# Text attention put in another order, with two unread products of the identity ahead of each half's transposes

## The edit

On TensorE the weighing is split into its two key tiles, each ahead of a half's transposes; two products of the identity with itself, whose result nothing reads, stand ahead of each half's transposes and write to the bank that these fill; the transpose of the text keys and their weighing are done for each sample instead of for four. Eight mask products a half become two, from a wider copy of the mask that GpSimd makes early. The banks of `turned_tx` and `ctx_ps` change places. VectorE's work for the last image sample is split and moved to turns 2, 3 and 5 of the loop, and GpSimd's with it. Five unread products stand in the first turn of the image pipeline.

```diff
...
         TG = 4
-        turned_ps, turned_tx, ctx_ps = (b_pv[0], b_misc), b_proj, b_pv[1]
+        turned_ps, turned_tx, ctx_ps = (b_pv[0], b_misc), b_pv[1], b_proj
         one_slot = work[:, 0:2304].bitcast(BF16).rearrange("p (n s) -> p n s", n=TOP * TILES)
...
             sp.wait_ge(s_tpv, B)
-            sp.wait_ge(s_tpx, B // TG)
+            sp.wait_ge(s_tpx, B)
             load_w1(sp, W1_LATE)
...
                 final_scale(n)
-        def idle_products(n):
+        def idle_products(n, bk=b_score[3]):
             for i in range(n):
-                nc.tensor.matmul(b_score[3][:, 0:P], ident[:], ident[:], start=True, stop=True)
+                nc.tensor.matmul(bk[:, 0:P], ident[:], ident[:], start=True, stop=True)
         def tail_pe(pe):
...
             split_values(0)
+            for c in range(RG):
+                last = nc.gpsimd.tensor_copy(mask_t[:, 32 * c:32 * c + 32], mask_a)
+            last.then_inc(s_tm, 1)
             def rows_of_table():
...
                         src = probs[:, s, groups, keys]
+                        if keys.start and b >= 2:
+                            pool.wait_ge(s_tTx, b - 1)
                         last = nc.gpsimd.tensor_tensor(dst, src, rsum[:, s, groups, None].broadcast_to(list(src.shape)),
...
                     last.then_inc(s_tP, 1)
-            text_scale(0)
-            text_scale(1)
-            after_rstd(B - 1)
-            for b in range(2, B):
+            for b in range(B):
                 text_scale(b)
+                if b == 3:
+                    after_rstd(B - 1)
             after_rstd(B)
...
                 nc.scalar.activation(pt_txt[:, b % 2, 1, :], turned_ps[1][:], ACT.Copy).then_inc(s_tte[1], 1)
-            def text_keys_out(g):
-                act.wait_ge(s_tT, 2 * TG * (g + 1))
-                if g:
-                    act.wait_ge(s_tpx, g)
-                nc.scalar.activation(ptx, turned_tx[:], ACT.Copy).then_inc(s_ttx, 1)
+            def text_keys_out(b):
+                act.wait_ge(s_tTx, b + 1)
+                if b >= TG:
+                    act.wait_ge(s_tpx, b - TG + 1)
+                at = b % TG * P
+                nc.scalar.activation(ptx[:, at:at + P], turned_tx[:, at:at + P], ACT.Copy).then_inc(s_ttx, 1)
             def text_context(g):
-                act.wait_ge(s_tpx, g + 1)
+                act.wait_ge(s_tpx, TG * (g + 1))
                 src = ctx_ps[:].rearrange("p (b f a q) -> p f b a q", b=TG, f=2, a=2)
...
                     text_exp(b, 0)
+                if b == 3:
+                    text_keys_out(0)
+                if b >= 3:
+                    text_keys_out(b - 2)
+                if b < B:
                     text_exp(b, 1)
...
                     text_turned_out(b - 1)
-                if b and b % TG == 0:
-                    text_keys_out(b // TG - 1)
                 if b % TG == 1 and b > 1:
...
                 norm_stats([h_all[:, B * IT + i, :] for i in range(TT)], stats, mv).then_inc(s_mv, 1)
-            def after_attention(b):
+            def attention_sum(b):
                 dve.wait_ge(s_o, b + 1)
...
                 last.then_inc(s_att, 1)
-                dve.drain()
+            def attention_stats(b):
                 for i in range(IT):
...
                 last.then_inc(s_mv2, 1)
+            def after_attention(b):
+                attention_sum(b)
+                dve.drain()
+                attention_stats(b)
             def after_norm(b, dst):
...
                     text_turned_out(b - 1, 0)
+                if b == 2:
+                    attention_sum(B - 1)
+                if b == 3:
+                    attention_stats(B - 1)
                 if b < B:
...
                     text_turned_out(b - 1, 1)
-                if b == 1:
-                    after_attention(B - 1)
-                if b == 2:
+                if b == 5:
                     after_norm(B - 1, n2)
...
                 scores(b, 0)
+                if b == 0:
+                    idle_products(5, b_proj)
                 if b >= 2:
...
                     pe.wait_ge(s_ke, B + 1)
+                    pe.wait_ge(s_tm, 1)
                 groups = (2 * half, 2 * half + 1)
-                for c in range(RG):
-                    for r in groups:
-                        rows = slice(32 * r, 32 * r + 32)
-                        nc.tensor.matmul(b_score[r][32 * c:32 * c + 32, NI:T], mask_a[rows, :],
-                                         mask_b[rows, RG - 1, P - NT:P], start=True, stop=False, skip_group_check=True)
+                for r in groups:
+                    rows = slice(32 * r, 32 * r + 32)
+                    nc.tensor.matmul(b_score[r][:, NI:T], mask_t[rows, :], mask_b[rows, RG - 1, P - NT:P],
+                                     start=True, stop=False, skip_group_check=True)
                 for f in range(2):
...
             def text_turn(b, half):
-                pe.wait_ge(s_tP, 2 * b + half + 1)
                 if b:
...
                     pe.wait_ge(s_cx, 4 * (B - 1) + 2)
-                    if half:
-                        pe.wait_ge(s_lge, B - 1)
-                if b and b % TG == 0 and half == 1:
-                    pe.wait_ge(s_ttx, b // TG)
+                idle_products(2, turned_ps[half])
+                pe.wait_ge(s_tP, 2 * b + half + 1)
                 for i in range(2):
...
                                                    src[:, kt * P:kt * P + P], ident[:])
-                if half == 1:
-                    at = b % TG * P
-                    last = nc.tensor.transpose(turned_tx[:, at:at + P],
-                                               probs_tx[:, b % 2].rearrange("p r k -> p (r k)"), ident[:])
                 last.then_inc(s_tT, 1)
-            def text_weigh(b):
-                for half in range(2):
-                    pe.wait_ge(s_tte[half], b + 1)
-                if b % TG == 0:
-                    if b:
-                        pe.wait_ge(s_tcx, b // TG)
-                    else:
-                        pe.wait_ge(s_att, B)
-                for kt in range(2):
-                    for f in range(2):
-                        for r in range(RG):
-                            src = pt_txt[:, b % 2, r // 2, kt * NI + r % 2 * P + f * 2 * NT:kt * NI + r % 2 * P + (f + 1) * 2 * NT]
-                            at = (b % TG * 2 + f) * 2 * NT
-                            last = nc.tensor.matmul(ctx_ps[32 * r:32 * r + 32, at:at + 2 * NT],
-                                                    v_all[:, b, kt, f * P + 32 * r:f * P + 32 * r + 32], src,
-                                                    start=(b % TG == kt == f == 0), stop=False, skip_group_check=True)
-                last.then_inc(s_tpv, 1)
-            def text_weigh_text(g):
-                pe.wait_ge(s_ttx, g + 1)
-                for j in range(TG):
-                    for f in range(2):
-                        for r in range(RG):
-                            rows = slice(32 * r, 32 * r + 32)
-                            at = (2 * j + f) * 2 * NT
-                            last = nc.tensor.matmul(ctx_ps[rows, at:at + 2 * NT], v_txt[rows, TG * g + j, f, :],
-                                                    ptx[rows, at:at + 2 * NT], start=False, stop=True,
-                                                    skip_group_check=True)
+            def text_turn_keys(b):
+                pe.wait_ge(s_tP, 2 * b + 2)
+                if b >= 2:
+                    pe.wait_ge(s_ttx, b)
+                elif b == 0:
+                    pe.wait_ge(s_att, B)
+                at = b % TG * P
+                nc.tensor.transpose(turned_tx[:, at:at + P], probs_tx[:, b % 2].rearrange("p r k -> p (r k)"), ident[:]
+                                    ).then_inc(s_tTx, 1)
+            def text_weigh(b, kt):
+                if kt == 0:
+                    for half in range(2):
+                        pe.wait_ge(s_tte[half], b + 1)
+                    if b % TG == 0:
+                        if b:
+                            pe.wait_ge(s_tcx, b // TG)
+                        else:
+                            pe.wait_ge(s_lge, B - 1)
+                for f in range(2):
+                    for r in range(RG):
+                        src = pt_txt[:, b % 2, r // 2, kt * NI + r % 2 * P + f * 2 * NT:kt * NI + r % 2 * P + (f + 1) * 2 * NT]
+                        at = (b % TG * 2 + f) * 2 * NT
+                        last = nc.tensor.matmul(ctx_ps[32 * r:32 * r + 32, at:at + 2 * NT],
+                                                v_all[:, b, kt, f * P + 32 * r:f * P + 32 * r + 32], src,
+                                                start=(b % TG == kt == f == 0), stop=False, skip_group_check=True)
+                if kt:
+                    last.then_inc(s_tpv, 1)
+            def text_weigh_text(b):
+                pe.wait_ge(s_ttx, b + 1)
+                for f in range(2):
+                    for r in range(RG):
```

(24 more changed lines are left out.)

## The program it belongs to

```python
def _L0_attn_ref(x, W_DKV, W_UK, W_UV, W_UQ, W_O):        # h = 16 heads of hd = 16
    c_kv = x @ W_DKV
    k = (c_kv @ W_UK).reshape(b, t, h, hd)
    v = (c_kv @ W_UV).reshape(b, t, h, hd)
    q = (x @ W_UQ).reshape(b, t, h, hd)
    scores = jnp.einsum('bqhd,bkhd->bhqk', q, k) * scale
    scores = jnp.where(causal, scores, -jnp.inf)
    probs = jax.nn.softmax(scores, axis=-1)
    ctx = jnp.einsum('bhqk,bkhd->bqhd', probs, v).reshape(b, t, d)
    return ctx @ W_O
...
h = _L0_tok_ref(x, L0_tok_W, L0_tok_gamma)                # patches @ W, layer norm: image tokens
h = jnp.concatenate([h, _L0_txt_ref(x_txt, L0_txt_weight)], axis=1)   # ternary text embedding
h = h + _L0_attn_ref(_layernorm(h), ...)
h = h + _L0_ffn_ref(_layernorm(h), ...)                   # 8 experts, top 2, ReLU, layer norm behind it
```

## Where the time went without the edit

| what | value |
|---|---|
| median of 3 runs | 700.52 us (698.62 to 700.62) |
| the profiled execution's own time | 703.17 us |
| its span in the profile | 701.1 us |
| TensorE (PE) busy | 610.6 us, 87% of the span |
| VectorE (DVE) busy | 346.4 us, 49% |
| ScalarE (ACT) busy | 280.8 us, 40% |
| GpSimd (POOL) busy | 266.8 us, 38% |
| mean granted TensorE clock | 0.923 |
| the text loop, by TensorE's timeline | about 251 to 304 us |
| the experts' blocks | from about 345 us |

### Profiler output for the unedited kernel

One profiled execution on the slowest core, in us unless ns is written; L12 is line 12 of the kernel. 1 busy time (PEld: TensorE's weight loads), 2 busy tenths in 40 slices (PEclk: granted clock), 3 DMA queues, 4 the chain that ended last, 5 costly groups with the idle time before them and its releaser, 6 DMA issues.

```text
span 701.1 us, 18093 instructions
## 1 busy us (share of the span) xinstructions
PE 610.6 (87%) x7072; PEld 507.8 (72%) x7073; DVE 346.4 (49%) x698; ACT 280.8 (40%) x703; POOL 266.8 (38%) x320
## 2 busy tenths in 40 slices
PE   8799999999998898861799999999999999999700
PEld 6556667676676664551699999999999999999600
DVE  5467788887887756426823223232322323223155
ACT  2656747667345254410042423324233332423123
POOL 6100101101021024400247766555554655555347
PEclk9889999999999996655799999999999999999955
DMA  7766574866211541187122222212222221222143
GB/s 246 265 214 195 187 253 131 276 193 209 61 48 58 216 176 68 26 330 236 34 66 39 38 37 37 38 30 38 37 38 38 31 43 31 38 37 37 18 150 126
DMA packets 36664, 76.54 MB, mean 109 GB/s; under 512 B 6176, under 2 KB 24800, under 8 KB 34432
## 3 DMA queue, kind: packets, MB, share of 16 engines
q1 hardware_dynamic: 26880, 64.17, 26.7%
q0 software_dynamic: 9728, 11.56, 10.4%
HBM read 62.98 MB, written 12.73 MB: 108 GB/s over the span
## 4 chain that ended last, share of the span: by engine, by line
PE 65%; DVE 10%; ACT 7%; issue 6%; DMA 5%; POOLq 2%; DVEq 2%; POOL 2%; SPq 1%; ACTq 0%
PE quad L734 22%; PE bank L745 21%; DMA region<-table 4%; ACT region L984 3%; DVE work L1149 3%; PE bank L1530 2%; PE bank L1508 2%; PE bank L1408 2%; ACT region L952 2%; PE quad L1481 2%; PE bank L723 1%; DVE part L1087 1%; PE quad L1418 1%; PE quad L1448 1%; ACT scratch L974 1%
## 5 line engine op out<-in xcount | busy, mean ns | idle before, releaser
L734 PEld LDWEIGHTS quad<-work,scratch 128*128 128x128 f32 x1376 | 160.2, 192 | 3.6 <-ACT work L471 1.5
L734 PE MATMUL quad<-work,scratch 128*128 128x128 f32 x1376 | 160.8, 275 | 1.0 <-ACT work L471 1.0
L745 PE MATMUL bank<-region,work 128*128 x688 | 155.5, 379 | 0.0
L745 PEld LDWEIGHTS bank<-region,work 128*128 128x128 f32 x688 | 127.4, 190 | 15.6
L419 POOL DMA_INDIRECT sum_rows<-work x43 | 85.6, 1992 | 112.1 <-DVE work L652 109.0
L649 DVE TENSOR_TENSOR work<-bank,work 128x256 f32<-128x256 f32 x43 | 18.3, 425 | 179.1 <-PE bank L745 179.1
L471 ACT ACTIVATE work<-bank 128x256 f32<-128x256 f32 x43 | 16.6, 385 | 221.0 <-PE bank L723 221.0
L479 ACT ACTIVATE work<-quad,scratch 128x128 f32<-128x128 f32 x344 | 93.7, 392 | 4.6 <-PE quad L734 4.6
L1149 DVE TENSOR_REDUCE work<-quad 128x4 f32<-128x1024 f32 (+1 forms) x48 | 56.5, 1220 | 20.2 <-PE quad L1444 14.8
L984 ACT ACTIVATE region<-quad 128x1024 f32<-128x1024 f32 x48 | 46.7, 1030 | 32.3 <-PE quad L1481 30.9
L952 ACT ACTIVATE region<-region 128x1000 f32<-128x1000 f32 x52 | 53.8, 1041 | 14.1 <-DMA region<-table 13.7
(11 more groups left out here) (220 smaller groups left out, 836.2 us busy)
## 6 DMA issues: line engine op xcount, KB each, us to landing
region<-table SPq DMA_DIRECT2D x64, 500.0 KB, 4.6
region<-w SPq DMA_DIRECT2D x16, 1024.0 KB, 8.7
region<-sum_rows SPq DMA_DIRECT2D x9, 256.0 KB, 4.8
work<-x_patches SPq DMA_DIRECT2D x8, 256.0 KB, 4.9
n_rows<-region SPq DMA_DIRECT2D x8, 256.0 KB, 3.3
sum_rows<-region SPq DMA_DIRECT2D x8, 256.0 KB, 3.9
out<-region SPq DMA_DIRECT2D x8, 256.0 KB, 2.3
work<-b SPq DMA_DIRECT2D x1, 1024.0 KB, 5.3
```

The lines of the kernel that those rows point to most:

```text
L734: last = nc.tensor.matmul(hid[par][c // 4][:, c % 4 * P:c % 4 * P + P], w1_cur[:, par, k, c * P:c * P + P], xg_t[:, k, :], start=(k == 0), ...
L745: last = nc.tensor.matmul(y_ps[par][:, 0:D], h_t[:, par, c, :], w2_sb[:, e, c, :], start=(c == 0), stop=(c == FC - 1))
```

## Expected

The prediction took TensorE's clock together with short waits to bind the text loop. Gains of 7.8 us in six turns and 1.9 us in the output product gave 700.5 - 9.7 = 690.8 us, stated as 690.5 us, range 682 to 701.

## Timing with the edit

New time over old: 0.9943, so faster.

The changed kernel took 694.14 us (median of 22 runs, 690.47 to 696.67) beside 699.28 us (22 runs, 691.69 to 705.9) for the kernel before: a ratio of 0.9943, with a 95% interval of 0.9923 to 0.9964. That is 2.5 to 5.4 us of 699.28 us, about 4 us, where the forecast's sum came to 9.7 us.

A forecast was written before the change was run, and what follows sets the result against it.

The forecast's parts named there:

- the forecast's sum: Text loop and output product together: 7.8 us from six shorter turns plus 1.9 us from the output product, 9.7 us.
- the clock would hold: Text loop: a turn 3.7 us busy out of about 4.2 us should hold the full clock in most turns.
- TensorE's work in a turn: Text loop: the four added products raise TensorE's work from about 3.0 us to about 3.7 us a turn.
- turns of 4.2 us: Text loop: six turns at 4.2 us take 25.2 us instead of 33.0 us, gaining 7.8 us.
- The 3.0 us: Text loop: TensorE's work in a turn before the change, taken as 3.35/5.00 of a 4.52 us turn.
- The 0.66 us: Text loop: the four added products of a turn, priced as four transposes of the same shape at full clock.
- The waiting: Text loop: most added products replace TensorE's waits, which the new order also shortens; 3.7 us busy of about 4.2 us.
- 33.0 us of one profiled execution: Text loop before: six turns between the weighings at 268.32 and 301.31 us, 5.5 us each, the base of the gain.
- The way to the other side: Text loop: clock falls anyway, 32 products of 0.33 us add up to 10 us; half hidden, about 705 us; slower 0.14.

## Review

### Why the prediction was right in direction and wrong in size

**The main cause.** The new order keeps TensorE at its full clock through the text loop. With the new order alone, the unread products of the text loop taken out and the five of the image part left in, the granted clock stayed at 1.00 through the loop in both traces, the stage from the first text mask to the end of the text router took 53.6 and 53.5 us instead of 66.2 and 60.7 us in two traces of the kernel before, and the kernel took 0.9885 and 0.9899 of the time before. The unread products then give a part of this back: with them the stage takes 58.3 and 60.0 us, and the kernel 0.9943 and 0.9954.

That it is the clock, and hardly shorter turns, is seen where both orders ran at a granted 1.00. Without the unread products, the three turns from the weighing of sample 4 to that of sample 7 took 11.58 us in the old order (second trace of before) and 11.27 us in the new one; the three turns ahead of them took 19.4 us in the old order, most of it at 0.50 and with the text keys' part of four samples in it, and 14.2 us in the new one. With the unread products put into the old order alone, its clock stayed at 1.00 too in the one trace taken, and its six turns took 28.7 us, no more than the 29.0 us of the changed kernel. That kernel as a whole took 0.9982 of the time before (0.9951 to 1.0012), no gain that the runs resolve.

**What lies behind the order's effect, as far as it was argued only.** In the trace of before the clock fell near 268 us, after waits of 1.55 us (the transposes waited for the router's logits) and 1.24 us (they waited for GpSimd's scaling) in the first turns:

```profile
260.20 0.63 PE L1652 MATMUL bank<-ident,scratch 128*128 128x128 f32 x4 [1.55 <-DVE logit L1226]
...
266.76 0.66 PE L1652 MATMUL bank<-ident,scratch 128*128 128x128 f32 x4 [1.24 <-POOL scratch L935]
```

The same places of the new order alone show no wait for the logits and 0.38 us. In the two windows from 257 to 267 us, ahead of the fall, TensorE was busy 3.45 and 3.49 us of 5.00 us in one trace of before and 3.19 and 3.62 us in the other; with the new order alone it was 4.90 and 4.66 us, and 4.90 and 4.62 us. The exchange of two banks takes the transposes out of the router's way, and VectorE's work for the last image sample has gone to later turns. Which of these matters, or of the change's other parts, wasn't tried apart. With the new order alone, neither a wait of 1.28 us later in the loop nor one of 1.57 us behind it brought the clock down at once (the output product after the second took 2.00 us, its time at the full clock), so a single wait of that length does not decide it. The Trainium skill ("TensorE: Matmul & The Clock Gate", the section "A second HAM failure mode: psum-queue depth-cycling") describes a bf16 kernel, cycling through PSUM banks, in which frequent short idling between groups of matmuls lets the clock go back and forth between its two levels. The trace of before agrees as far as the short idling goes, with no wait over 1.55 us in the loop ahead of the first fall; that the banks are the reason here was not shown.

**Right: the clock would hold.** I forecast that the loop would stay at the full clock, because the unread products would fill its waits and the new order shorten them, and that the output product behind it would shrink from 3.78 us to about 1.9 us. The loop ran at 1.00 in both traces of the changed kernel, but it did so without the unread products as well: the order was enough. The output product took 1.99 us in one trace and 3.64 us in the other, and 3.78 and 2.00 us in the two of the kernel before, so these traces show no gain of the change there.

**Wrong: TensorE's work in a turn, and with it turns of 4.2 us.** This is the step that failed. The forecast gave a turn 3.0 us of TensorE work and 0.66 us more for four unread products, 3.7 us in all, and about 0.5 us of waiting: 4.2 us, 25.2 us for six turns. The changed kernel took 29.0 us, 4.83 us a turn. Over its six turns TensorE was busy 27.38 us of 29.00 us, 4.56 us a turn, more than the whole turn that was forecast; with the new order alone it was 21.80 us of 25.46 us, 3.63 us a turn. So both terms of the work were too small. The 3.0 us scaled a window's 3.35 us busy of 5.00 us down to a turn of 4.52 us, though TensorE was idle in the part of that window outside the turn, and the 3.35 us all belong to the turn; the new order has more work in a turn on top (in the three last turns of the loop, at the full clock and without the products, 9.67 us beside 8.03 us). The 0.66 us is the time of four transposes, which are four records, while each unread product is recorded twice: a pair takes 0.55 us up to the transposes behind it, so the four of a turn take 1.10 us.

The waiting was not what failed: 0.27 us a turn was left of it, less than forecast. But there was little to replace. The new order without the products waits 0.61 us a turn and takes 25.5 us, 4.24 us a turn, which is what I had given to the kernel with them. In the six turns the products add 5.6 us of busy time and take away 2.0 us of waiting; in the whole text stage they add 7.3 us (44.13 to 51.45 us busy) and take away 2.6 us, and the stage grows by 4.7 us. Groups of TensorE in the text stage (busy, mean ns, then idle before), first of the new order alone, then of the changed kernel:

```profile
L1670 PE MATMUL bank<-ident,scratch 128*128 128x128 f32 x64 | 10.3, 283 | 1.3 <-POOL scratch L944 1.2
L1701 PE MATMUL bank<-region 128*32 128x64 f32 x256 | 6.7, 224 | 3.5 <-ACT region L1054 1.8 <-DVE work L1327 1.3 <-DVE region L1320 0.4
```

```profile
L706 PE MATMUL bank<-ident 128*128 128x128 f32 x64 | 11.3, 299 | 0.0
L1671 PE MATMUL bank<-ident,scratch 128*128 128x128 f32 x64 | 9.6, 273 | 0.0
L1702 PE MATMUL bank<-region 128*32 128x64 f32 x256 | 6.7, 224 | 2.2 <-ACT region L1054 0.9 <-DVE work L1327 0.9 <-DVE region L1320 0.4
```

The unread products (L706) take away the 1.3 us ahead of the transposes (L1670, L1671) and 1.3 us ahead of the weighing (L1701, L1702). I had taken the idle share from the old order (3.35 us busy of 5.00 us) and put the filling on top of an order that had already removed part of that idling.

**Wrong: one trace stood for all executions.** The forecast set the new turns against 33.0 us of one profiled execution, whose own time of 703.17 us was above the median of 700.52 us known then. In a second trace of the kernel before the clock fell once in the loop, not twice; the six turns took 31.0 us (266.71 to 297.68 us) and the output product 2.00 us. Against that execution the changed kernel's first trace gains 2.3 us in the stage, against the first one of before 7.9 us; the measured gain of about 4 us lies between. The runs of before go from 692.79 us at a mean clock of 0.949 to 701.85 us at 0.925. The Trainium skill says in the same page, in the section "What's actually happening", that what watches TensorE's activity runs freely and is not set back when a kernel starts. It adds that the number of matmuls at the lower clock at a kernel's start therefore differs from run to run. The runs of before differ as well, but that this is the reason in a loop behind 250 us no run here shows.

**The way to the other side** that I named, a clock that falls all the same with the products on top, was seen in neither trace of the changed kernel's loop; that the products cost time on a TensorE that is the limit was seen, at the full clock, and by 4.7 us of the stage instead of up to 10 us.

### What to carry to other kernels

Two remedies for the same low clock do not add up: here the order alone and the unread products alone each kept it up. Try an order with fewer waits by itself before filling the waits with unread products, because products that stand where nothing is left to wait for lengthen the loop, in this kernel by 4.7 us of 58.3 us. Price a filler from a row of its own kind: here a product of the identity took twice the time of a transpose of the same shape. And where the clock falls within a stage, take several traces of the kernel before: the one at hand may be an execution in which it fell more often than usual, and the forecast gain is then too large.

### What was not expected of the hardware

In both traces of the kernel before the granted clock stayed at 0.50 while TensorE was almost never idle: 5.00 us busy of 5.00 us from 272 to 277 us and 4.82 us of 5.00 us after it, and it rose only in the window from 282 to 287 us. The recorded busy time alone did not tell when it would rise.

The start of the text moved between executions of one kernel and between kernels whose work on TensorE is the same in the first 30 us. The first text mask came at 250.99 and 249.37 us in the kernel before, at 248.35 and 248.61 us in the changed one, and at 253.33 and 252.39 us with the new order alone. It goes with the clock between 20 and 30 us, ahead of every edit to TensorE's work: 0.86 and 1.00 in the two traces of before, 0.85 and 1.00 in those of the changed kernel, and 0.67 and 0.70 with the new order alone. With the unread products in the old order it was 0.67 and the mask came at 254.28 us; with only the five early ones, 0.69 and 253.07 us. What sets that was not found.
